# Vision block on eight cores: key chunks of the softmax sums added on GpSimd, and the token product in f16 parts

## The edit

Two computations are moved or recast, and all four engine lists are new.

Sums of layer 2: GpSimd adds the two key chunks of `pT` into a new tile `ps` (step `ps`, six per image, two heads each), and TensorE multiplies only `ps` by the selection, 12 f32 products per image instead of 24. `ps` has four slots, so the last two additions of an image wait for the first sums.

Token product: the folded pixels are laid out as three chunks of 128 rows and a tail of 6, instead of four chunks of 98. ScalarE makes their f16 high part (`xh`), GpSimd the low part (`xl`), and the weights are split once at the start. TensorE then makes 20 f16 products per image instead of 8 f32 ones; the tail's parts are stacked into one product. In the lists, `sm` stands after `ms`, `ps` comes after all six squares `sq` on GpSimd, and `mgx` and the biases after `ps`.

```diff
-KC, KR = 4, 98
+KC, KR = 4, 128
+TAIL = 6
+PS_SLOTS = 4
...
+    tail = np.zeros((128, 2), np.float32)
+    tail[0:TAIL, 0] = 1.0
+    tail[2 * TAIL:3 * TAIL, 1] = W_SCALE
+    c["tail_rows"] = tail
...
-s2@45 s2@67 qk@0 qk@1 s1@23 s2@45 s2@01 qk@6 qk@7 qk@4 nmT@5 qk@6 st@01 st@23 st@45 st@01 st@23 st@45 sm@7 sm s1@01 s1@23
-x1T@4 sm ctx@5 ms@6 ms ms gT@4 qk1@0 o2@1 o2@7 rstd@6 qk1@4 gb@7 rstd@3 rstd@6 rstd@2 gb@1 ctx@0 ctx@3 o2@7 s1@56 s1@12 gb@0
-v2@3 v1@7 wo@3 tok@0 rstd@3 v2@5 qk1@4 v2@7 rstd@6 v2@5 s1@23 s2@01 proj@7 x2T@6 s2@01 s2@23 s2@45 qk@7 qk@6 s1@01 s2@23
-s2@45 qk@7 qk@6 qk@2 nmT@7 qk@3 st@45 st@67 st@01 st@45 st@67 st@01 sm@2 sm s1@01 s1@45 x1T@3 sm ctx@6 ms@7 ms ms gT@3 qk1@0
...
+tok@7 proj@6 x2T@7 s2@45 s2@23 s2@01 qk@6 s2@45 s1@23 qk@7 s1@01 s2@45 qk@6 qk@7 qk@4 nmT@5 qk@6 st@23 st@45 st@01 x1T@7
+st@23 st@45 st@01 s1@23 ms@6 ms ms sm@4 s1@01 o2@5 sm ctx@7 sm rstd@6 rstd@2 qk1@3 gT@0 o2@1 o2@6 rstd@2 v1@5 gb@4 ctx@6
+ctx@1 gb@0 rstd@2 gb@7 qk1@5 rstd@4 qk1@3 v2@6 s1@01 wo@7 v2@2 v2@4 rstd@6 v2@7 s2@01 s1@45 tok@2 proj@3 x2T@7 s2@01 s2@56
...
-bias bias bl nx2l bl bl root1 bias bl bl h2b mgx nx1l sq sq sq sq sq sq bias bias bl ol ol bias ol h1b root2 bias bias bl
...
+xl bias root2 h1b bl bl nx2l bias bias bl root1 bl h2b sq sq sq sq nx1l sq sq ps ps ps ps ps ps mgx bias bias bl bl bias xl
+ol ol ol bias root2 h1b bl bl nx2l bias bias bl root1 bl h2b sq sq sq sq nx1l sq sq ps ps ps ps ps ps mgx bias bias bl bl
...
-        weff = sb("weff", [KR, KC, D])
+        weff = sb("weff", [KR, 2, KC, D], F16)
...
-        xa = sb("xa", [KR, KC, NPATCH])
-        xb = sb("xb", [KR, KC, NPATCH])
+        xab = sb("xab", [KR, 2, KC, NPATCH])
         xs = sb("xs", [KR, KC, TP])
+        xp = sb("xp", [KR, 2, KC, TP], F16)
...
+            def x_low(img, _):
+
+                pool.wait_ge(*s_xh.at(img, 1))
+                nc.gpsimd.tensor_tensor(xp[:, 1], xs[:], xp[:, 0], op=ALU.subtract).then_inc(s_xl.up(), 1)
+
+            def chunk_sum(img, t):
+
+                pool.wait_ge(*read_out(img, "st", t))
+                if t >= PS_SLOTS:
+                    pool.wait_ge(*made(img, "sm", (t - PS_SLOTS) // 2))
+                elif img > 0:
+                    pool.wait_ge(*made(img - 1, "sm", 2 if t < 2 else 1))
+                nc.gpsimd.tensor_tensor(ps[:, t % PS_SLOTS], pT[:, 2 * t:2 * t + 2, 0, :], pT[:, 2 * t:2 * t + 2, 1, :],
+                                        op=ALU.add).then_inc(s_ps.up(), 1)
...
-                pe.wait_ge(*s_fold.at(img, 1))
-                for c in range(2):
-                    for k in range(KC):
-                        last = mm(o[0:TC, c * D:c * D + D], xs[:, k, c * TC:c * TC + TC], weff[:, k, :], k == 0, k == KC - 1)
+                pe.wait_ge(*s_xh.at(img, 1))
+                for c in range(2):
+                    for w in range(2):
+                        for k in range(3):
+                            mm(o[0:TC, c * D:c * D + D], xp[:, 0, k, c * TC:c * TC + TC], weff[:, w, k, :], w + k == 0, False)
+                    if c == 0:
+                        pe.wait_ge(*s_xl.at(img, 1))
+                    for k in range(3):
+                        mm(o[0:TC, c * D:c * D + D], xp[:, 1, k, c * TC:c * TC + TC], weff[:, 0, k, :], False, False)
+                    last = mm(o[0:TC, c * D:c * D + D], xp[:, 1, 3, c * TC:c * TC + TC], weff[:, 1, 3, :], False, True)
                 last.then_inc(full(img, "tok", 0), 1)
...
-                pe.wait_ge(*read_out(img, "st", 2 * u + 1))
-                for c in range(2):
-                    for j in range(GROUP):
-                        last = mm(o[32 * j:32 * j + 32, 0:T], sel_sum[:, u, :], pT[:, GROUP * u + j, c, :], u + c == 0, u + c == 3)
+                pe.wait_ge(*s_ps.at(img, 2 * u + 2))
+                for j in range(GROUP):
+                    last = mm(o[32 * j:32 * j + 32, 0:T], sel_sum[:, u, :], ps[:, (2 * u + j // 2) % PS_SLOTS, j % 2, :], u == 0, u == 2)
                 last.then_inc(full(img, "sm", u), 1)
...
+            for k in range(KC):
+                act.wait_ge(s_weff, 2 * len([block for block in BASIS_BLOCKS if block[0] <= k]))
+                nc.scalar.activation(weff[:, 0, k, :], banks[:, k, 0:D], ACT.Copy,
+                                     scale=W_SCALE if k < 3 else tail_rows[:, 1:2]).then_inc(s_weff_high, 1)
+
+            def x_high(img, _):
+
+                act.wait_ge(*s_fold.at(img, 1))
+                if img > 0:
+                    act.wait_ge(*made(img - 1, "tok", 0))
+                nc.scalar.activation(xp[:, 0, 0:3], xs[:, 0:3], ACT.Copy)
+                nc.scalar.activation(xp[:, 0, 3], xs[:, 3], ACT.Copy, scale=tail_rows[:, 0:1]).then_inc(s_xh.up(), 1)
...
-                    act.wait_ge(*made(img - 1, "sm", t // 2))
+                    act.wait_ge(*s_ps.at(img - 1, t + 1))
...
-                last = V.tensor_copy(weff[:, k, :], banks[0:KR, k, 0:D])
+                dve.wait_ge(s_weff_high, k + 1)
+                last = V.scalar_tensor_tensor(weff[:, 1, k, :], banks[:, k, 0:D], W_SCALE, weff[:, 0, k, :], ALU.mult, ALU.subtract)
...
-                V.tensor_tensor(xs[:, :, 1:T], xa[:], xb[:], op=ALU.add).then_inc(s_fold.up(), 1)
+                dve.wait_ge(*s_xl.at(img, 0))
+                V.tensor_tensor(xs[:, :, 1:T], xab[:, 0], xab[:, 1], op=ALU.add).then_inc(s_fold.up(), 1)
 
...
-                V.tensor_tensor(h1[:].rearrange("p a b -> p (a b)"), psum(img, "tok", 0)[0:TC, 0:2 * D],
-                                posb[:].rearrange("p a b -> p (a b)"), op=ALU.add).then_inc(free(img, "tok", 0), 1)
+                V.scalar_tensor_tensor(h1[:].rearrange("p a b -> p (a b)"), psum(img, "tok", 0)[0:TC, 0:2 * D], 1.0 / W_SCALE,
+                                       posb[:].rearrange("p a b -> p (a b)"), ALU.mult, ALU.add).then_inc(free(img, "tok", 0), 1)
```

More of the change, by code:

```diff
@@ L57, with chunk_rows @@
 FOLDED = PATCH * PATCH // 2 + 2
-BASIS_BLOCKS = [(k, c) for k in range(KC) for c in range(CH) if c * FOLDED < (k + 1) * KR and (c + 1) * FOLDED > k * KR]
+ROWS = CH * FOLDED
+assert ROWS == 3 * KR + TAIL
+def chunk_rows(k):
+    return range(k * KR, (k + 1) * KR) if k < 3 else [3 * KR + i % TAIL for i in range(3 * TAIL)]
+BASIS_BLOCKS = [(k, c) for k in range(KC) for c in range(CH) if any(row // FOLDED == c for row in chunk_rows(k))]
 def fold_pairs():
@@ L85, in fold_basis @@
     cos[:, first == mirror] /= 2
+    flat = np.zeros((PATCH * PW, CH, ROWS), np.float32)
+    for c in range(CH):
+        flat[:, c, c * n:(c + 1) * n] = cos
     out = np.zeros((PATCH * PW, CH, KC * KR), np.float32)
-    for c in range(CH):
-        out[:, c, c * n:(c + 1) * n] = cos
+    for k in range(KC):
+        rows = list(chunk_rows(k))
+        out[:, :, k * KR:k * KR + len(rows)] = flat[:, :, rows]
     halves = out.reshape(2, 72, CH, KC, KR).transpose(1, 0, 2, 3, 4)
@@ L166 @@
[L166 to L170, removed]
@@ L196 @@
[L196 to L200, removed]
+tok@0 x1T@1 qk1@0 v1@7 qk1@6 qk1@5 s1@34 s1@12 tok@7 s1@56 s1@34 x1T@7 s1@56 s1@01 ctx@2 qk1@3 v1@4 ctx@7 ctx@5 qk1@6 qk1@7
@@ new lines @@
+s1@23 s2@01 qk@4 qk@7 qk@0 nmT@1 qk@6 st@45 st@01 st@23 x1T@7 st@45 st@01 st@23 s1@45 ms@6 ms ms sm@0 s1@12 o2@3 sm ctx@7 sm
+rstd@6 rstd@4 qk1@5 gT@1 o2@2 o2@6 rstd@0 v1@4 gb@6 ctx@3 ctx@2 gb@4 rstd@1 gb@0 qk1@6 rstd@7 qk1@5 v2@4 s1@23 wo@0 v2@1
+v2@7 rstd@4 v2@0 s2@23 s1@67 tok@1 proj@0 x2T@1 s2@23 s2@45 s2@67 qk@0 s2@12 s1@34 qk@5 s1@67 s2@01 qk@2 qk@5 qk@0 nmT@1
+qk@4 st@23 st@01 st@56 x1T@7 st@23 st@01 st@45 s1@23 ms@6 ms ms sm@0 s1@45 o2@1 sm ctx@7 sm rstd@6 rstd@2 qk1@3 gT@4 o2@5
+o2@6 rstd@2 v1@1 gb@0 ctx@4 ctx@5 gb@6 rstd@7 gb@2 qk1@1 rstd@0 qk1@3 v2@6 s1@45 wo@2 v2@0 v2@7 rstd@6 v2@2 s2@45 s1@01
@@ new lines @@
+qk1@5 v2@4 s1@23 wo@0 v2@1 v2@7 rstd@4 v2@0 s2@23 s1@67 tok@1 proj@0 x2T@1 s2@23 s2@45 s2@67 qk@0 s2@12 s1@34 qk@5 s1@67
+s2@01 qk@2 qk@5 qk@0 nmT@1 qk@4 st@23 st@01 st@56 x1T@7 st@23 st@01 st@45 s1@23 ms@6 ms ms sm@0 s1@45 o2@1 sm ctx@7 sm
+rstd@6 rstd@2 qk1@3 gT@4 o2@5 o2@6 rstd@2 v1@1 gb@0 ctx@4 ctx@5 gb@6 rstd@7 gb@2 qk1@1 rstd@0 qk1@3 v2@6 s1@45 wo@2 v2@0
+v2@7 rstd@6 v2@2 s2@45 s1@01 tok@7 proj@6 x2T@7 s2@45 s2@23 s2@01 qk@6 s2@45 s1@23 qk@7 s1@01 s2@45 qk@6 qk@7 qk@4 nmT@5
+qk@6 st@23 st@45 st@01 x1T@7 st@23 st@45 st@01 s1@23 ms@6 ms ms sm@4 s1@01 o2@5 sm ctx@7 sm rstd@6 rstd@2 qk1@3 gT@0 o2@1
@@ new lines @@
+sm@0 s1@45 o2@1 sm ctx@7 sm rstd@6 rstd@2 qk1@3 gT@4 o2@5 o2@6 rstd@2 v1@1 gb@0 ctx@4 ctx@5 gb@6 rstd@7 gb@2 qk1@1 rstd@0
+qk1@3 v2@6 s1@45 wo@2 v2@0 v2@7 rstd@6 v2@2 s2@45 s1@01 tok@7 proj@6 x2T@7 s2@45 s2@23 s2@01 qk@6 s2@45 s1@23 qk@7 s1@01
+s2@45 qk@6 qk@7 qk@4 nmT@5 qk@6 st@23 st@45 st@01 x1T@7 st@23 st@45 st@01 s1@23 ms@6 ms ms sm@4 s1@01 o2@5 sm ctx@7 sm
+rstd@6 rstd@2 qk1@3 gT@0 o2@1 o2@6 rstd@2 v1@5 gb@4 ctx@6 ctx@1 gb@0 rstd@2 gb@7 qk1@5 rstd@4 qk1@3 v2@6 s1@01 wo@7 v2@2
+v2@4 rstd@6 v2@7 s2@01 s1@45 tok@2 proj@3 x2T@7 s2@01 s2@56 s2@23 qk@4 s2@01 s1@56 qk@7 s1@23 s2@01 qk@4 qk@7 qk@0 nmT@1
@@ new lines @@
```

(61 more changed lines are left out.)

136 lines of the change are left out of this document (57 added, 79 removed).

## The program it belongs to

```python
x_fft = jnp.fft.rfft2(patches, norm='ortho').real * freq_weight_h[..., :, None] * freq_weight_w   # 196 patches, 3 channels, 16x9
h = concat([cls, x_fft_flat @ proj_w.T + proj_b]) + pos_emb                # 197 tokens x 192
# layer 1: 12 heads of 16
n = layernorm(h); q, k, v = n @ Wq + bq, n @ Wk + bk, n @ Wv + bv
h = h + (softmax over the queries(q k^T / 4) @ v) @ Wo + bo
# layer 2: 12 heads of 64, q and k normalised by head, gates by token and head
n = layernorm(h); q, k, v = n @ qkv_w + qkv_b
attn = softmax(layernorm(q) * scale @ layernorm(k)^T)                     # softmax over the keys
h = h + (gates * (attn @ v)) @ proj_w + proj_b
```

## Baseline

| | |
|---|---|
| time, median of 3 runs | 744.41 us (741.84 to 820.95) |
| the profiled execution's own time | 742.57 us |
| span of its slowest core | 740.8 us (eight cores: 737.1 to 740.8) |
| TensorE matmuls busy | 694.0 us, 94% of the span |
| VectorE, ScalarE, GpSimd busy | 562.3, 543.3 and 416.7 us: 76%, 73% and 56% |
| TensorE in the chain of work that ended last | 83% |
| mean granted TensorE clock, median of each die | 0.969 and 0.975 |

### Its profile

One profiled execution on the slowest core, in us unless ns is written; L12 is line 12 of the kernel. 1 busy time (PEld: TensorE's weight loads), 2 busy tenths in 40 slices (PEclk: granted clock), 3 DMA queues, 4 the chain that ended last, 5 costly groups with the idle time before them and its releaser, 6 DMA issues.

```text
span 740.8 us, 25087 instructions; the slowest of 8 cores (737.1 to 740.8 us)
## 1 busy us (share of the span) xinstructions
PE 694.0 (94%) x9824; PEld 587.8 (79%) x9824; DVE 562.3 (76%) x1484; ACT 543.3 (73%) x1621; POOL 416.7 (56%) x546
## 2 busy tenths in 40 slices
...
## 3 DMA queue, kind: packets, MB, share of 16 engines
...
## 4 chain that ended last, share of the span: by engine, by line
PE 83%; DVE 5%; ACT 5%; DMA 2%; POOL 2%; issue 1%; SPq 1%; POOLq 0%; DVEq 0%; ACTq 0%
PE banks L696 81%; DMA pT<-in_wk 2%; PE banks L742 2%; ACT p L1059 1%; DVE wqk_mean L1201 1%; DVE nmax L1264 1%; DVE nmax L1362 1%; SPq L557 1%; PE banks L926 1%; POOL oT L687 1%; POOL qkn L668 1%; POOL sq L662 0%; ACT parts L1015 0%; DVE rsumT L1385 0%; DVE pT L1205 0%
## 5 line engine op out<-in xcount | busy, mean ns | idle before, releaser
L1059 ACT ACTIVATE p<-banks,nmax 99x197 f32<-99x197 f32 x384 | 158.6, 438 | 18.6 <-DVE nmax L1264 18.2
L1264 DVE TENSOR_REDUCE nmax<-banks 99x4 f32<-99x788 f32 x96 | 91.9, 974 | 74.1 <-PE banks L696 73.8
L668 POOL TENSOR_TENSOR qkn<-qkn,ln_b 128x396 f32<-128x396 f32 x96 | 80.5, 852 | 106.3 <-DVE qkn L1356 106.3
L696 PE MATMUL banks<-qkb 64*99 64x197 f16 x2304 | 129.2, 249 | 2.4 <-POOL qkb L673 1.2
L696 PEld LDWEIGHTS banks<-qkb 64*99 64x99 f16 x2304 | 107.1, 123 | 12.0 <-issue 6.1
L673 POOL TENSOR_TENSOR qkb<-qkn,qkb 128x396 f16<-128x396 f32 x96 | 89.2, 937 | 36.5 <-ACT qkb L1079 36.4
L696 PE MATMUL banks<-x2T,wqkc 128*128 128x198 f16 (+1 forms) x960 | 91.7, 251 | 1.9 <-DVE x2T L1299 1.9
L1362 DVE TENSOR_REDUCE nmax<-banks 99x4 f32<-99x788 f32 x96 | 89.0, 971 | 0.9 <-PE banks L696 0.9
L696 PEld LDWEIGHTS banks<-x2T,wqkc 128*128 128x128 f16 (+1 forms) x960 | 82.2, 98 | 6.6 <-issue 2.2
L1117 ACT ACTIVATE pT<-banks 99x788 f32<-99x788 f32 x96 | 71.1, 838 | 20.8 <-PE banks L696 20.5
L1059 ACT ACTIVATION_READ_ACCUMULATOR p<-banks,nmax 99x1 f32 x384 | 84.3, 220 | 0.0
...
...
## 6 DMA issues: line engine op xcount, KB each, us to landing
...
```

The costliest lines, as they stand in the source:

```text
L668: nc.gpsimd.tensor_tensor(normed, normed, ln_b[:].unsqueeze(2).to_broadcast([128, 2, TP]), op=ALU.add).then_inc(s_qkb.up(), 1)
L696: return nc.tensor.matmul(o, l, r, start=first, stop=last)
L1059: last = nc.scalar.activation(p1[0:TC, h, c, :], o[0:TC, j, c * T:c * T + T], ACT.Exp, bias=nmax1[:, c, h:h + 1], accum_out=sum1[:, c, h:h ...
L1264: V.tensor_reduce(nmax1[:, :, 2 * n:2 * n + 2].rearrange("p c h -> p h c"), pair(img, "s1", n)[0:TC, :, 0:2 * T].rearrange("p h (c q) -> p ...
```

## Expected

TensorE was taken as the bound, busy for 694.0 of 740.8 us. From 744.4 us, minus 36.2 us of products, plus 4 us of waits, gave about 712 us, between 700 and 732.

## Timing with the edit

Run time went up by 3.4%.

| | before | after |
|---|---|---|
| median of the runs | 743.2 us | 768.95 us |
| ratio of after to before, 95% interval | | 1.0337 (1.0318 to 1.0355) |
| span of the slowest core | 740.8 us | 767.4 us |

The account below looks back on a forecast made before the run.

Parts of the forecast that it names:

- 36.2 us of products: TensorE, whole run: the sums lose 19.2 us and the token product 17.0 us, together 36.2 us.
- 4 us would come back as waits: All engines: 4 us allowed for waits that open when every engine is near 75 to 80% busy.
- VectorE nothing: Work added to the other engines: ScalarE gains about 1 us per image, VectorE gains none.
- nearly fits into idle time: GpSimd, between squares and biases: six additions, 5.1 us per image, against 6.6 us idle waiting for qkn.
- forecast 81: GpSimd: 96 chunk additions of a square's size, 846 ns each, 81 us.
- forecast 30: GpSimd: 16 low parts of twice a qkb's size, about 1.9 us each, 30 us.
- forecast 17.0: TensorE, token product: 320 f16 products at 88 ns take 28.2 us instead of 45.2, so 17.0 us go.
- 19.2 were forecast: TensorE, sums: half of the products stay, so 19.2 of 38.4 us busy time go.
- The other way out that the prediction named: TensorE waits out GpSimd's 5.1 us burst in each image, 82 us, giving about 790 us; chance of slower 0.06.

## Looking back

### Why the prediction was wrong

The forecast was 712 us, from 744: TensorE, busy for 94% of the span, would lose 36.2 us of products, and 4 us would come back as waits. Measured were 769 us against 743.

**The main cause.** Costs that the forecast had put at nothing took back all that the moved work saved: GpSimd's additions stop VectorE, and the new order makes TensorE's other products dearer (the third miss). The first four additions of an image run straight behind two squares, and VectorE's operation that comes due in that stretch, the scaling of layer 1's values with two inputs in SBUF, stands still until GpSimd pauses: two of them took 4.98 us where a pair takes 0.49 when GpSimd is idle, while GpSimd ran from 427.96 to 433.02 us without a gap. VectorE fills 93% of the middle of the run, and TensorE waits for it about 1 us per image. With one wait added, so that GpSimd starts the additions only after that scaling, the kernel took 754.9 us instead of 769.0: 14.1 us. With the sums put back on TensorE instead it took 769.7 us. So as it was placed, the move of the sums gained nothing; with the wait it gained 14.8 us. It also lost nothing: the 26 us by which the changed kernel is slower than the old one remain without a single addition. They lie in the rest of the change, of which the second and third miss are measured.

**The step that failed.** The prediction said "VectorE nothing" and counted GpSimd's additions as work that "nearly fits into idle time". It took idle time of GpSimd, 6.6 us per image, as free. In part of that idle time VectorE's two-input operations ran. VectorE's busy time rose from 562 to 635 us; with the additions gone it was 588, so they account for 47 of the 73 us. The rest came without them: the small gate operation `glog`, for one, took 0.72 us instead of 0.17 beside a square of GpSimd. The page before gives the two engines' busy time side by side, 76% and 56%, and doesn't show that they hold each other up; but its trace had a sign of it: the fold of the pixels took 1.66 us where it ran against GpSimd's low parts of the output, and 0.97 at the start of the run, where it did not.

```profile
15.19 0.97 DVE L1239 TENSOR_TENSOR xs<-xa,xb 98x784 f32<-98x784 f32 x1
...
343.47 2.51 POOL L687 TENSOR_TENSOR oT<-on,oT 128x394 f16<-128x394 f32 x2 [0.34 <-ACT oT L1132]
343.57 1.66 DVE L1239 TENSOR_TENSOR xs<-xa,xb 98x784 f32<-98x784 f32 x1
```

**The second miss: the start.** The prediction took the lists' new heads for granted and costed only the middle of the run. VectorE's new list has five steps of weight preparation ahead of the first image's fold; the first token product started at 40.8 us instead of 16.2. With the old heads of VectorE's, ScalarE's and GpSimd's lists alone the kernel took 761.2 us, 7.8 less; with the heads and the wait 746.9, so the two losses are separate and add.

**The third miss: the same products cost TensorE more in the new order.** The prediction kept every other step of TensorE at its old price. With the wait added TensorE had next to no wait left in the middle of the run and still needed 41.0 us per image, where it needed 41.45 before and the forecast's saving makes it 39.2: over 16 images some 29 us, by estimate, the largest part of the miss. Of these, 9.3 us are the two savings that came out smaller (below). Another part is shown by a run. Layer 1's score products work on 32 rows, two heads on half of the array's rows, and two neighbouring steps ran side by side: 0.57 us for a pair, 0.54 for one alone. The list before has 34 such neighbours, the new one 3. In the kernel before, parting 28 of them, nothing else, raised the time from 743.6 to 754.5 us and the scores' busy time from 37.2 to 51.8 us; the changed kernel shows 52.0. The Trainium skill (TensorEngine Tiling (Array Packing), section "Key Properties") says that different tiles of the array can load weights and multiply in parallel; the trace agrees, with 16 products in 0.57 us against 8 in 0.54. These 11 us were measured on the kernel before; on the changed one, with both edits above, bringing score steps together gave 6.9 us and 740.0 us in all, but by shorter waits rather than by pairs that overlap, so the size there stays open.

**What was right, and what was sized wrong.** GpSimd's additions took 82.5 us, forecast 81, and the low parts 27.1, forecast 30. The token product saved 13.7 us of busy time, forecast 17.0. The sums saved 13.2 us of busy time where 19.2 were forecast: three isolated groups of eight matmul records take 0.52 to 0.54 us each, where 16 in a row took 0.88, so half the products don't take half the time.

**The other way out that the prediction named,** that TensorE would wait out GpSimd's burst of 5.1 us at the sums of each image and end at 790 us, had the direction and the wrong place. TensorE did not wait there: the idle time ahead of the sums was 0.0. The burst was paid by VectorE, in an operation that has nothing to do with the sums, and it reached TensorE through the scale of the heads, which it waited for 15.1 us in all instead of 2.6.

**What stays open.** The gap to the forecast is 57 us. The stall (14.1), the start (7.8) and the parted pairs (11.0, on the other kernel) are measured, 33 us; products that saved less than forecast are 9.3 us by busy time (36.2 - 26.9). The forecast had itself allowed 4 us for waits, so 57 + 4 - 33 - 9, some 19 us, no run isolates. The traces show where they may lie, by estimate. About 9 of them are in TensorE's own work per image (29 - 9.3 - 11.0): other groups with the same products got dearer, layer 2's scores above all, from 129.2 to 135.5 us of busy time; that the new order does this too was not tried. Some 10 are lost in the first five images: even with the old heads the sixth image's token product started at 190.6 us instead of 180.9. No run put the token product back by itself, so what its extra steps on ScalarE and GpSimd cost is open too.
